# Two mixture-of-experts blocks around attention: a busy TensorE in the fronts, eight output buffers, gathers ahead of scatters, and a third DRAM accumulator

## The chip, the cores and the metric

The kernel runs on one NeuronCore of one Trainium2 chip. A time is the device time of one execution in microseconds (us). Three runs of the kernel before gave 1795.31, 1797.13 and 1798.61 us, median 1797.13. The profiled execution took 1800.1 us by the same clock; its span, from the first to the last instruction, is 1798.3 us, and all trace times count from the start of that span. Engines: PE is TensorE (PEld its weight loads), DVE VectorE, ACT ScalarE, POOL GpSimd, SP SyncE.

## The reference

The input x has 2048 tokens of 256 numbers. `LN` is a layer norm without gain or bias.

```
x = x + 0.5 * ffn(LN(x))
x = x + attention(LN(x))        # causal, 4 groups x 4 heads, head size 128, rotary positions
x = x + 0.5 * ffn(LN(x))

ffn:   score = softmax(x @ w_cls.T)              # 64 choices: 32 experts, 32 empty ones
       pick the 8 largest of score + bias; weights = their scores, normalised, times 1.5
       each expert takes at most 128 tokens:  y = (silu(x Wg) * (x Wu)) Wd
       out = sum of weight * y over the experts, times (1 + sum of the weights of the empty choices)
attention:  per head  s = q k^T, masked;  p = softmax(s);  r += (p v) Wo
```

All arithmetic is on 32-bit floats; in attention each operand is split in a high and a low part and a product is three matmuls.

## The kernel before, in words

Each part (`ffn`, `attention`, `ffn`) is one block in which every engine walks its own list of instructions and waits on semaphores. Tokens lie in 16 tiles of 128.

**The front of an ffn.** DVE takes the statistics of x and, with ACT, makes 16 normalised tiles `xn`. For q = 0..7 (two tiles each) PE transposes four 128x128 pieces (L423), ACT copies them out of PSUM (`evict`, L359), and PE makes the logits of the pair before with eight matmuls of 64 columns (L412). After all eight copies ACT runs `exponent(0)` and `exponent(1)` (L366), each on one half of the tokens; DVE's `choose(0)` and `choose(1)` (L549) surround them: row maximum, subtraction, the exponential, sum, division, eight largest, mask. Then PE ranks the chosen tokens of each expert (`rank`, L435 to L440), DVE marks slots, PE picks the token numbers, and `tok_index` is ready (L641). SP's queue meanwhile issues in this order: classifier weights, expert weights of the first four experts, the zero fill of both DRAM accumulators (L290), four stores of `xn`, the next four experts' weights, two stores of `score`. The DRAM rows written by the `xn` and `score` stores are what the gathers read.

**The experts.** For expert e, POOL gathers 128 rows (`gather`, L326), PE transposes them (`turn`), multiplies (`gate_up`), ACT applies silu, DVE the product, PE `down`, ACT scales by the weight into one of four buffers `ys` (`weigh`, L392), and POOL scatters the 128 rows with an addition in DRAM into accumulator `SUM_OF[e]` (`scatter`, L335). Two scatters into the same accumulator may not overlap, so `scatter` waits for the landing of the one before in its accumulator, and `weigh(e)` waits for the landing of scatter e - 4. `SUM_OF` alternates between 0 and 1, and the last two experts are both in 1. POOL issues 12 gathers and then alternates:

```
for e in range(E):
    scatter(e)
    if e + ROWS_IN < E:
        gather(e + ROWS_IN)
```

Weights of four experts (1.5 MB) are fetched at a time; SP issues fetch i when `gate_up` of expert 4(i - 2) is done. All 32 experts have their own place in SBUF.

**The end of an ffn.** SP waits until all scatters into accumulator 0 have landed and loads it in four quarters of 512 KB (L310), then the same for accumulator 1. DVE adds each of the 16 tiles of each accumulator, scaled by `factor`, to x (L688). In the second ffn, SP stores each quarter of x as soon as the last accumulator has been added to it.

**Attention.** `head_plan` and `opening_plan` write out one list of steps that all engines walk: `S` scores of 128 rows against a chunk of up to 512 keys (three matmuls, L1183; maximum on DVE, L1308), `E` its exponential with the row's partial sum (ACT, L1095), `N` the reciprocal of the row sum (DVE, L1322 and L1324), `T` transposes of probabilities (PE L1197, ACT L1102, DVE L1330), `V` the product with values (L1210), `O` and `R` the output projection (L1224, L1344), `X`/`Y` the projection and rotation of the next head's queries. Row block a covers rows 128a to 128a + 127; its last chunk is 128 wide where a is a multiple of 4. Four PSUM banks hold score chunks, so a chunk waits for the exponential of the chunk four before it.

Of the kernel before, what the change touches and what calls it, by code (L numbers as in the profile page):

```python
# [7 lines left out]
F32 = mybir.dt.float32  # L8
# [22 lines left out]
ROWS_IN, ROWS_OUT = 12, 4  # L31
FETCH = 4
SUMS = 2
SUM_OF = [0 if e % 2 == 0 and e < E - 2 else 1 for e in range(E)]
# [149 lines left out]
def ffn(nc, n, c, sem, x, x_loaded, w, out):  # L184
# [11 lines left out]
    with top:  # L196
# [8 lines left out]
        wgu = sb("wgu", [P, E, MC, 2 * FF], F32)  # L205
        wd = sb("wd", [P, E, M], F32)
# [15 lines left out]
        factor = sb("factor", [P, NT], F32)  # L222

# [29 lines left out]
        acc_zeroed = sem("acc_zeroed")  # L253
        fetched = [sem(f"fetched{i}") for i in range(E // FETCH)]
# [22 lines left out]
        def _(sp):  # L277
# [4 lines left out]
            def fetch(i):  # L282
                es = slice(i * FETCH, (i + 1) * FETCH)
                sp.dma_start(wgu[:, es].rearrange("p e c f -> p (e c) f"),
                             w["gate_up"][es].rearrange("e (c p) f -> p (e c) f", p=P)).then_inc(fetched[i], 16)
                sp.dma_start(wd[:, es], w["down"][es].rearrange("e p m -> p e m")).then_inc(fetched[i], 16)
# [32 lines left out]
        def _(pool):  # L319
# [22 lines left out]
            for e in range(ROWS_IN):  # L342
                gather(e)
            pool.wait_ge(acc_zeroed, 16 * SUMS)
            for e in range(E):
                scatter(e)
                if e + ROWS_IN < E:
                    gather(e + ROWS_IN)

        @block.scalar  # L350
        def _(act):
# [17 lines left out]
            nc.scalar.activation(small[:, 1, :], small[:, 0, :], ACT.Sqrt).then_inc(root_done, 1)  # L369
            act.wait_ge(cls_banked, 1)  # L370
# [8 lines left out]
            exponent(0)  # L379
# [22 lines left out]
        def _(pe):  # L402
            pe.wait_ge(w_loaded, 32)
# [68 lines left out]
            def gate_up(e):  # L472
# [5 lines left out]
                for half in range(2):  # L478
                    for ch in range(MC):
                        ins = pe.matmul(gu_bank[e % 2][:, half * CAP:(half + 1) * CAP],  # L480
                                        wgu[:, e, ch, half * FF:(half + 1) * FF], rows_t[:, e % 2, ch, :],
# [3 lines left out]
            def down(e):  # L485
                pe.wait_ge(act_ready, e + 1)
                if e >= 2:
                    pe.wait_ge(y_done, e - 1)
                pe.matmul(y_bank[e % 2], act_t[:, e % 2, :], wd[:, e, :], start=True, stop=True).then_inc(y_banked, 1)

            pick(0)
# [232 lines left out]

def chunk_no(a, ch):
# [9 lines left out]
def head_plan():  # L735
# [9 lines left out]
    def scores(a, nxt=0):  # L745
# [19 lines left out]
    def items(i, js):  # L765
        for m, j in enumerate(js):
# [7 lines left out]
            elif len(waiting["N"]) > 1:  # L774
# [89 lines left out]
def opening_plan():  # L864
# [14 lines left out]
    plan += [("N", (q,), 0) for q in range(NB)]  # L879
# [8 lines left out]
def attention(nc, c, ffn_signals, x, w, cos_dram, sin_dram):  # L888
# [17 lines left out]
    with top:  # L906
# [23 lines left out]
        inv_sum = sb("inv_sum", [P, ROWS], F32)  # L930
        early = ExitStack()
# [19 lines left out]
        r_added = sem("r_added")  # L951

# [100 lines left out]
        def _(act):  # L1053
            act.wait_ge(var_ready, 1)
            nc.scalar.activation(small[:, 1, :], small[:, 0, :], ACT.Sqrt).then_inc(root_done, 1)
            for q in range(NT // 2):
# [5 lines left out]
            def steps(plan, kind, hh, g, h):  # L1062
                for what, which, nxt in plan:
# [27 lines left out]
                    elif what == "E":  # L1091
                        a, ch = which
                        width = min(BW, (a + 1) * P - ch * BW)
                        act.wait_ge(max_ready, (hh + nxt) * ROWS + a + 1)
                        nc.scalar.activation(prob[(a // NB) % 2][:, a % NB, ch * BW:ch * BW + width],  # L1095
                                             score_bank(a, ch)[:, 0:width], ACT.Exp, bias=neg_max[:, a % STATS:a % STATS + 1],
# [14 lines left out]
        def _(pe):  # L1111
            for q in range(NT // 2):
# [12 lines left out]
            def steps(plan, kind, hh, g, h):  # L1125
                for what, which, nxt in plan:
# [38 lines left out]
                    elif what == "S":  # L1165
# [6 lines left out]
                        width = min(BW, (a + 1) * P - ch * BW)  # L1172
# [9 lines left out]
                        for m, (qi, ki) in enumerate(PAIRS):  # L1182
                            ins = pe.matmul(out, qt[:, qi, a * P:(a + 1) * P], kt[:, ki, ch * BW:ch * BW + width],  # L1183
# [47 lines left out]
        def _(dve):  # L1231
# [23 lines left out]
            def steps(plan, kind, hh, g, h):  # L1255
                for what, which, nxt in plan:
# [44 lines left out]
                    elif what == "S":  # L1301
# [3 lines left out]
                        width = min(BW, (a + 1) * P - ch * BW)  # L1305
# [9 lines left out]
                    elif what == "N":  # L1315
                        a, = which
                        st = a % STATS
                        n = a // NB + 1
                        row = (hh + nxt) * ROWS + a
                        dve.wait_ge(exp_done, (hh + nxt) * CHUNKS + chunk_no(a, n - 1) + 1)  # L1320
# [14 lines left out]
                    elif what == "R":  # L1335
# [4 lines left out]
                        if half == 0:  # L1340
                            dve.wait_ge(inv_ready, hh * ROWS + tt + NB)
# [60 lines left out]
```

## Time and profile before

| | |
|---|---|
| median of three runs | 1797.13 us |
| profiled execution, its own time | 1800.1 us |
| its span | 1798.3 us |
| first ffn | 8.1 to 199.4 us, first gather at 61.30 |
| attention | 199.7 to 1602 us |
| second ffn | 1603.3 to 1798.3 us, first gather at 1656.35 |
| PE / DVE / ACT / POOL busy, share of the span | 85% / 72% / 55% / 21% |

A timeline row gives start, duration, engine, line, operation, output <- inputs, shapes, the count of merged instructions, and in brackets how long the engine had been idle before it and on whom it waited. "SPq" rows are the issue of DMAs on SP's queue, not their transfer. A POOL row of DMA_INDIRECT is the time in which POOL writes the descriptors of one gather or scatter. In the chain of waits, a "DMA" piece runs from the start of the issue to the landing.

### The profile page before, as it was taken

The numbers are of one execution on the slowest core, as the hardware profiler recorded it, in microseconds if no ns is written. First come the engines' busy times: TensorE is split into PE (matmuls) and PEld (weight loads), VectorE is DVE, ScalarE is ACT, GpSimd is POOL, SyncE is SP. The second block draws the span as 40 slices with busy tenths as digits, with TensorE's granted clock in tenths as the row PEclk, the third lists the DMA queues.
The fourth block names the chain that finished last, engine by engine and source line by source line (L and its number), as shares of the span: only waits on it lengthen the run. The fifth ranks groups of instructions, "written<-read, shape, count | busy, mean of one in ns | idle before, by whom it ended". The sixth has DMA issues, their size and how long they took to land. (4 is left out here: it accounts for less than half of the span.)

```text
span 1798.3 us, 28561 instructions
## 1 busy us (share of the span) xinstructions
PE 1528.0 (85%) x8850; PEld 1266.6 (70%) x8850; DVE 1286.1 (72%) x3064; ACT 983.3 (55%) x2433; POOL 385.5 (21%) x323
## 2 busy tenths in 40 slices
PE   4664279999999999999999999999999999965761
PEld 4553268877877787778777878787777877755651
DVE  4521777878788778787778778888878787865413
ACT  2111166666666666666666666667666666641110
POOL 1466041120204020202040201203120202001763
PEclk9678599999999999999999999999999999985886
DMA  8476400000000000000000000000000000024866
GB/s 271 133 177 118 139 4 5 3 3 6 0 7 7 8 1 6 0 6 6 7 3 7 4 3 3 3 7 7 4 4 6 0 3 0 1 98 144 218 149 169
DMA packets 77152, 78.22 MB, mean 43 GB/s; under 512 B 8320, under 2 KB 74752, under 8 KB 76800
## 3 DMA queue, kind: packets, MB, share of 16 engines
q1 hardware_dynamic: 64768, 59.22, 10.4%
q0 software_dynamic: 12288, 17.83, 5.4%
q8 instruction: 46, 0.75, 0.2%
q14 instruction: 50, 0.41, 0.1%
HBM read 52.63 MB, written 24.41 MB: 43 GB/s over the span
## 5 line engine op out<-in xcount | busy, mean ns | idle before, releaser
L1210 PE MATMUL at_o<-at_pt,at_vv 128*128 128x512 f32 (+3 forms) x1920 | 516.0, 387 | 22.4 <-DVE at_pt L1330 20.0
L1102 ACT ACTIVATE at_pt<-at_t 128x512 fp32r<-128x512 f32 (+3 forms) x640 | 334.4, 533 | 331.1 <-PE at_t L1197 329.0
L1183 PE MATMUL at_s<-at_kt,at_qt 128*128 128x512 f32 (+3 forms) x1920 | 451.7, 371 | 23.7 <-ACT at_prob L1095 18.2
L1330 DVE TENSOR_TENSOR at_pt<-at_t,at_pt 128x512 fp32r<-128x512 f32 (+3 forms) x640 | 380.6, 606 | 102.4 <-ACT at_pt L1102 98.1
L1095 ACT ACTIVATE at_prob<-at_s,at_neg_max 128x512 f32<-128x512 f32 (+3 forms) x640 | 393.2, 629 | 44.3 <-DVE at_neg_max L1313 23.0
L1183 PEld LDWEIGHTS at_s<-at_kt,at_qt 128*128 128x128 f32 x1920 | 332.4, 189 | 106.3 <-ACT at_prob L1095 44.1
L1308 DVE TENSOR_REDUCE at_row_max<-at_s 128x1 f32<-128x512 f32 (+2 forms) x576 | 336.8, 617 | 30.6 <-PE at_s L1183 22.6
L1210 PEld LDWEIGHTS at_o<-at_pt,at_vv 128*128 128x128 f32 x1920 | 304.3, 190 | 58.0 <-issue 20.3
L1045 POOL TENSOR_TENSOR at_swapped<-at_swapped,at_sin 128x512 f32<-128x512 f32 x80 | 106.4, 1330 | 1100.5 <-ACT at_swapped L1072 1100.5
L1197 PE MATMUL at_t<-ident,at_prob 128*128 128x128 f32 x2176 | 336.5, 274 | 0.6 <-ACT at_prob L1095 0.6
L1197 PEld LDWEIGHTS at_t<-ident,at_prob 128*128 128x128 f32 x2176 | 255.2, 141 | 43.0 <-issue 1.1
L1095 ACT ACTIVATION_READ_ACCUMULATOR at_prob<-at_s,at_neg_max 128x1 f32 x640 | 135.4, 212 | 0.0
L1072 ACT ACTIVATE at_swapped<-at_s 64x512 f32<-64x512 f32 x160 | 94.8, 592 | 49.2 <-PE at_s L1144 45.3
L1224 PE MATMUL at_t<-at_wo,at_ot 128*128 128x256 f32 x768 | 108.0, 287 | 12.3 <-DVE at_ot L1334 10.8
L335 POOL DMA_INDIRECT ffn_acc_dram<-ffn_ys,ffn_tok_index x64 | 102.6, 1603 | 65.5 <-ACT ffn_ys L392 37.0
L1224 PEld LDWEIGHTS at_t<-at_wo,at_ot 128*128 128x128 f32 x768 | 99.0, 189 | 22.6 <-DVE at_ot L1334 15.4
L1344 DVE SCALAR_TENSOR_TENSOR x<-at_t,at_inv_sum,x 128x256 f32<-128x256 f32 x256 | 106.1, 477 | 7.3 <-PE at_t L1224 6.4
L326 POOL DMA_INDIRECT ffn_rows<-ffn_row_dram,ffn_tok_index x64 | 64.0, 1000 | 218.5 <-DVE ffn_tok_index L641 199.9
L1048 POOL TENSOR_TENSOR at_turned<-at_turned,at_swapped 128x512 f32<-128x512 f32 x80 | 108.3, 1353 | 10.1 <-DVE at_turned L1288 4.1
L392 ACT ACTIVATE ffn_ys<-ffn_lg,ffn_rows 128x256 f32<-128x256 f32 x64 | 30.3, 473 | 145.7 <-DMA ffn_acc_dram<-ffn_ys,ffn_tok_index 137.5
L1288 DVE TENSOR_TENSOR at_turned<-at_s,at_cos 128x512 f32<-128x512 f32 x80 | 55.2, 690 | 65.2 <-ACT at_swapped L1072 64.4
L1144 PE MATMUL at_s<-at_xt,at_wq 128*128 128x512 f32 x384 | 100.8, 398 | 0.2 <-DVE at_turned L1288 0.2
(143 smaller groups left out, 1342.5 us busy)
## 6 DMA issues: line engine op xcount, KB each, us to landing
ffn_wgu<-in_L_ffn_w_gate_up_dram SPq DMA_DIRECT2D x16, 1024.0 KB, 6.3
ffn_acc_dram<-zeros SPq DMA_DIRECT2D x4, 2176.0 KB, 15.2
ffn_wd<-in_L_ffn_w_down_dram SPq DMA_DIRECT2D x16, 512.0 KB, 8.5
ffn_acc<-ffn_acc_dram SPq DMA_DIRECT2D x16, 512.0 KB, 6.0
ffn_row_dram<-ffn_xn SPq DMA_DIRECT2D x8, 512.0 KB, 7.6
x<-in_L_attn_x_dram SPq DMA_DIRECT2D x4, 512.0 KB, 5.5
at_wq_raw<-in_L_attn_w_aq_dram SPq DMA_DIRECT2D x16, 128.0 KB, 2.1
at_wo_raw<-in_L_attn_w_ao_dram SPq DMA_DIRECT2D x16, 128.0 KB, 2.0
```

Source lines behind the costliest of these rows:

```text
L335: pool.indirect_dma_start(out=acc_dram[a], out_offset=bass.IndirectOffsetOnAxis(tok_index[:, e:e + 1], 0), in_=ys[:, e % ROWS_OUT, :], in_ ...
L1045: pool.tensor_tensor(swapped[:, r, :], swapped[:, r, :], sin[:, cs], ALU.mult).then_inc(x_sin, 1)
L1048: pool.tensor_tensor(turned[:, r, :], turned[:, r, :], swapped[:, r, :], ALU.add).then_inc(x_turned, 1)
L1095: nc.scalar.activation(prob[(a // NB) % 2][:, a % NB, ch * BW:ch * BW + width], score_bank(a, ch)[:, 0:width], ACT.Exp, bias=neg_max[:, a ...
L1102: nc.scalar.activation(pt[:, item_no(i, j) % SLOTS, 0, c0:], t_bank[bank_of(kind, (what, which))][:, c0:], ACT.Copy).then_inc(t_hi, 1)
L1183: ins = pe.matmul(out, qt[:, qi, a * P:(a + 1) * P], kt[:, ki, ch * BW:ch * BW + width], start=m == 0, stop=m == 2 and ch < i)
L1197: ins = pe.transpose(bank[:, r * P:(r + 1) * P], prob[i % 2][:, r, j * P:(j + 1) * P], c["ident"][:, :])
L1210: ins = pe.matmul(o_bank[:, c0:], vv[:, vi, j, :], pt[:, slot, pi, c0:], start=m == 0 and j == 0, stop=m == 2 and j == NB * (i + 1) - 1)
L1224: ins = pe.matmul(bank[:, t * M:(t + 1) * M], ot[:, oi, tt * P:(tt + 1) * P], wo[:, wi, :], start=m == 0, stop=m == 2)
L1308: ins = dve.tensor_reduce(out, score_bank(a, ch)[:, 0:width], AX, ALU.max, negate=n == 1)
L1330: dve.tensor_tensor(pt[:, slot, 1, c0:], t_bank[bank_of(kind, (what, which))][:, c0:], pt[:, slot, 0, c0:].bitcast(F32), ALU.subtract).the ...
L1344: ins = dve.scalar_tensor_tensor(x[:, tt + t, :], bank[:, t * M:(t + 1) * M], inv_sum[:, tt + t:tt + t + 1], x[:, tt + t, :], ALU.mult, AL ...
```

## The change

`ffn`:

- `SUMS` goes from 2 to 3 and `SUM_OF[e]` is e mod 3: three DRAM accumulators are zeroed, scattered into in turn, loaded back and added. The SBUF buffer `acc` grows by 16 KB a partition; in exchange only 24 experts' weights have a place (`RESIDENT`), and the last two fetches go to places of experts already done, with a wait on `y_banked`.
- `ROWS_OUT` goes from 4 to 8.
- POOL issues 10 gathers (`AHEAD`), then for each expert gather(e + 10) ahead of scatter(e).
- PE runs matmuls with no use (`keep_warm`, 128x512 bf16, results overwritten): 30 at the start, 12 and 26 ahead of the two waits for a mask, 8 ahead of `pick(0)`.
- ACT runs one exponential of one column right after the square root (`primed`), and `exponent(0)` after `evict(5)` instead of after `evict(7)`.

`attention`:

- 32 matmuls with no use at the start of PE's list, and the same one-column exponential on ACT.
- `N` is one step for four rows (a reduction of 128x4xn and a reciprocal of four columns) instead of four.
- Where a is a multiple of 4 and above 0, the last two chunks are 384 and 256 wide instead of 512 and 128.

```diff
-ROWS_IN, ROWS_OUT = 12, 4
+ROWS_IN, ROWS_OUT, AHEAD = 12, 8, 10
 FETCH = 4
-SUMS = 2
-SUM_OF = [0 if e % 2 == 0 and e < E - 2 else 1 for e in range(E)]
+RESIDENT = 24
+SUMS = 3
+SUM_OF = [e % SUMS for e in range(E)]
...
-        wgu = sb("wgu", [P, E, MC, 2 * FF], F32)
-        wd = sb("wd", [P, E, M], F32)
+        wgu = sb("wgu", [P, RESIDENT, MC, 2 * FF], F32)
+        wd = sb("wd", [P, RESIDENT, M], F32)
...
             def fetch(i):
                 es = slice(i * FETCH, (i + 1) * FETCH)
+                to = slice(i * FETCH % RESIDENT, i * FETCH % RESIDENT + FETCH)
+                if i * FETCH >= RESIDENT:
+                    sp.wait_ge(y_banked, (i + 1) * FETCH - RESIDENT)
...
-            for e in range(ROWS_IN):
+            for e in range(AHEAD):
                 gather(e)
             pool.wait_ge(acc_zeroed, 16 * SUMS)
             for e in range(E):
+                if e + AHEAD < E:
+                    gather(e + AHEAD)
                 scatter(e)
-                if e + ROWS_IN < E:
-                    gather(e + ROWS_IN)
...
             nc.scalar.activation(small[:, 1, :], small[:, 0, :], ACT.Sqrt).then_inc(root_done, 1)
+            nc.scalar.activation(primed[:, :], c["spare"][:, :], ACT.Exp, scale=0.0).then_inc(exp_primed, 1)
...
                 evict(q)
                 if q < 2:
                     normalize(ON_ACT[q + 2])
-            exponent(0)
+                if q == 5:
+                    exponent(0)
             exponent(1)
...
+            def keep_warm(n):
+                for _ in range(n):
+                    ins = pe.matmul(gu_bank[0][:, :], c["ident16"][:, :],
+                                    c["ones16"][:, :].unsqueeze(1).to_broadcast([P, 512 // P, P]), start=True, stop=True)
+                ins.then_inc(kept_warm, 1)
+
+            keep_warm(30)
...
             for h in range(2):
                 ts = slice(h * HALF, (h + 1) * HALF)
+                keep_warm((12, 26)[h])
                 pe.wait_ge(mask_ready, h + 1)
...
+            keep_warm(8)
             pick(0)
...
+def chunk_cols(a, ch):
+
+    i, edges = a // NB, [c * BW for c in range(a // NB + 1)] + [(a + 1) * P]
+    if a % NB == 0 and i:
+        edges[i] -= P
+    return edges[ch], edges[ch + 1]
...
-        while len(waiting["N"]) > 1:
+        while waiting["N"]:
             plan.append(waiting["N"].pop(0))
         waiting["E"] += [("E", (a, ch), nxt) for ch in range(a // NB + 1)]
-        waiting["N"].append(("N", (a,), nxt))
+        if a % NB == NB - 1:
+            waiting["N"].append(("N", (a // NB,), nxt))
...
                         if n > 1:
-                            dve.tensor_reduce(row_sum[:, st, 0:1], row_sum[:, st, 0:n], AX, ALU.add).then_inc(sum_part, 1)
-                            dve.wait_ge(sum_part, (hh + nxt) * (ROWS - NB) + a - NB + 1)
-                        dve.reciprocal(inv_sum[:, a:a + 1], row_sum[:, st, 0:1]).then_inc(inv_ready, 1)
+                            dve.tensor_reduce(block_sum[:, :], row_sum[:, at, 0:n], AX, ALU.add).then_inc(sum_part, 1)
+                            dve.wait_ge(sum_part, (hh + nxt) * (BLOCKS - 1) + i)
+                        dve.reciprocal(inv_sum[:, NB * i:NB * i + NB],
+                                       block_sum[:, :] if n > 1 else row_sum[:, at, 0]).then_inc(inv_ready, 1)
```

## Rows read from the trace of the kernel before

**Rows 1.** The page: granted TensorE clock in 40 slices, in tenths.
```profile
PEclk9678599999999999999999999999999999985886
```

**Rows 2.** Busy time by stretch: window, busy by engine, PEclk, DMA share, GB/s.
```profile
300.00:1580.00 1280.00, 1222.70 (x7205) 1011.56 (x7203) 1036.26 (x2345) 851.48 (x2124) 190.68 (x144) 1.00 0.01 4
...
1620.00:1625.00 5.00, 5.00 (x26) 5.00 (x26) 0.92 (x2) 1.29 (x3) 0.00 (x0) 0.50 1.08 383
...
1635.00:1640.00 5.00, 1.72 (x6) 0.88 (x7) 4.44 (x26) 0.42 (x1) 0.00 (x0) 0.50 0.21 33
```

**Rows 3.** Waits of PE, 300 to 1580 us: total us, times, longest.
```profile
PE at_o L1210 <- DVE at_pt L1330: 19.1, 21, 1.2
PE at_s L1183 <- ACT at_prob L1095: 17.3, 29, 0.8
PE at_t L1224 <- DVE at_ot L1334: 9.4, 24, 0.6
```

**Rows 4.** Timeline of POOL, the experts of the second ffn.
```profile
1656.35 1.35 POOL L326 DMA_INDIRECT ffn_rows<-ffn_row_dram,ffn_tok_index  x1 [145.96 <-DVE ffn_tok_index L641]
...
1671.86 1.62 POOL L335 DMA_INDIRECT ffn_acc_dram<-ffn_ys,ffn_tok_index  x1 [0.30 <-issue]
...
1700.37 0.99 POOL L326 DMA_INDIRECT ffn_rows<-ffn_row_dram,ffn_tok_index  x1 [0.30 <-issue]
1701.66 1.59 POOL L335 DMA_INDIRECT ffn_acc_dram<-ffn_ys,ffn_tok_index  x1 [0.30 <-issue]
...
1759.04 1.55 POOL L335 DMA_INDIRECT ffn_acc_dram<-ffn_ys,ffn_tok_index  x1 [0.31 <-issue]
...
1780.14 1.82 POOL L335 DMA_INDIRECT ffn_acc_dram<-ffn_ys,ffn_tok_index  x1 [6.06 <-DMA ffn_acc_dram<-ffn_ys,ffn_tok_index]
```

**Rows 5.** Waits, 1655 to 1798 us: total us, times, longest.
```profile
POOL ffn_acc_dram L335 <- ACT ffn_ys L392: 18.7, 12, 3.5
...
POOL ffn_acc_dram L335 <- DMA ffn_acc_dram<-ffn_ys,ffn_tok_index: 9.1, 2, 6.1
```

**Rows 6.** The chain that ended last: start, us, what (second ffn).
```profile
1701.66 8.80 DMA ffn_acc_dram<-ffn_ys,ffn_tok_index
...
1767.98 3.82 DMA ffn_acc_dram<-ffn_ys,ffn_tok_index
...
1772.53 6.88 DMA ffn_acc_dram<-ffn_ys,ffn_tok_index
...
1784.16 4.02 DMA ffn_acc<-ffn_acc_dram
```

**Rows 7.** Timeline, second ffn's front: PE and ACT.
```profile
1612.73 1.97 PE L423 MATMUL ffn_xt<-ident,ffn_xn 128*128 128x128 f32 x8 [4.99 <-DVE ffn_xn L541]
...
1629.48 3.51 PE L412 MATMUL ffn_lg<-ffn_wcls_t,ffn_xn_t 128*128 128x64 f32 x16
...
1631.63 0.63 ACT L366 ACTIVATE ffn_score<-ffn_biased 128x512 f32<-128x512 f32 x1
```

**Rows 8.** Timeline of PE and ACT, the same work in the first ffn.
```profile
34.34 2.00 PE L412 MATMUL ffn_lg<-ffn_wcls_t,ffn_xn_t 128*128 128x64 f32 x16
...
36.50 0.63 ACT L366 ACTIVATE ffn_score<-ffn_biased 128x512 f32<-128x512 f32 x1
```

**Rows 9.** Issues of DMAs: transfer, engine, count, KB each, median us to landing.
```profile
ffn_acc_dram<-zeros SPq DMA_DIRECT2D x4, 2176.0 KB, 15.2
```

**Rows 10.** Timeline, end of the second ffn.
```profile
1774.78 6.54 DVE L688 SCALAR_TENSOR_TENSOR x<-ffn_acc,ffn_factor,x 128x256 f32<-128x256 f32 x16 [10.93 <-DMA ffn_acc<-ffn_acc_dram]
...
1788.27 6.42 DVE L688 SCALAR_TENSOR_TENSOR x<-ffn_acc,ffn_factor,x 128x256 f32<-128x256 f32 x16 [6.95 <-DMA ffn_acc<-ffn_acc_dram]
```

**Rows 11.** Timeline, first gather of the first ffn, and start of attention.
```profile
61.30 1.41 POOL L326 DMA_INDIRECT ffn_rows<-ffn_row_dram,ffn_tok_index  x1 [53.64 <-DVE ffn_tok_index L641]
...
199.68 0.34 SPq L997 DMA_DIRECT2D at_cos<-in_cos_dram  x1
```

**Rows 12.** Timeline of ACT, the first exponential of attention.
```profile
252.84 1.28 ACT L1095 ACT_TABLE_LOAD   x1
```

More of the change, by code:

```diff
@@ L253, in ffn @@
         acc_zeroed = sem("acc_zeroed")
+        exp_primed = sem("exp_primed")
+        kept_warm = sem("kept_warm")
         fetched = [sem(f"fetched{i}") for i in range(E // FETCH)]
@@ L480, in gate_up @@
                         ins = pe.matmul(gu_bank[e % 2][:, half * CAP:(half + 1) * CAP],
-                                        wgu[:, e, ch, half * FF:(half + 1) * FF], rows_t[:, e % 2, ch, :],
+                                        wgu[:, e % RESIDENT, ch, half * FF:(half + 1) * FF], rows_t[:, e % 2, ch, :],
                                         start=ch == 0, stop=ch == MC - 1)
@@ L488, in down @@
                     pe.wait_ge(y_done, e - 1)
-                pe.matmul(y_bank[e % 2], act_t[:, e % 2, :], wd[:, e, :], start=True, stop=True).then_inc(y_banked, 1)
+                pe.matmul(y_bank[e % 2], act_t[:, e % 2, :], wd[:, e % RESIDENT, :], start=True, stop=True).then_inc(y_banked, 1)
+            keep_warm(8)
             pick(0)
@@ L773, in items @@
                 flush_exp(1 if m else 0)
-            elif len(waiting["N"]) > 1:
+            elif waiting["N"]:
                 plan.append(waiting["N"].pop(0))
@@ L878, in opening_plan @@
     plan += [("E", (q, 0), 0) for q in range(NB)]
-    plan += [("N", (q,), 0) for q in range(NB)]
+    plan += [("N", (0,), 0)]
     return plan
@@ L930, in attention @@
         inv_sum = sb("inv_sum", [P, ROWS], F32)
+        block_sum = sb("block_sum", [P, NB], F32)
+        primed = sb("primed", [P, 1], F32)
         early = ExitStack()
@@ L951, in attention @@
         r_added = sem("r_added")
+        exp_primed = sem("exp_primed")
+        kept_warm = sem("kept_warm")
         XG = BLOCKS * (1 + H)
@@ L1055, in _ @@
             nc.scalar.activation(small[:, 1, :], small[:, 0, :], ACT.Sqrt).then_inc(root_done, 1)
+            nc.scalar.activation(primed[:, :], c["spare"][:, :], ACT.Exp, scale=0.0).then_inc(exp_primed, 1)
             for q in range(NT // 2):
@@ L1111, in _ @@
         def _(pe):
+            for _ in range(32):
+                ins = pe.matmul(o_bank[:, :], c["ident16"][:, :],
+                                c["ones16"][:, :].unsqueeze(1).to_broadcast([P, NB, P]), start=True, stop=True)
+            ins.then_inc(kept_warm, 1)
             for q in range(NT // 2):
@@ L1171, in steps @@
                             pe.wait_ge(x_lo, n + 3)
[L1172 removed]
+                        k0, k1 = chunk_cols(a, ch)
+                        width = k1 - k0
                         n = chunk_no(a, ch)
@@ L1182, in steps @@
                         for m, (qi, ki) in enumerate(PAIRS):
-                            ins = pe.matmul(out, qt[:, qi, a * P:(a + 1) * P], kt[:, ki, ch * BW:ch * BW + width],
+                            ins = pe.matmul(out, qt[:, qi, a * P:(a + 1) * P], kt[:, ki, k0:k1],
                                             start=m == 0, stop=m == 2 and ch < i)
@@ L1315, in steps @@
                     elif what == "N":
[L1316 to L1320, printed above, removed]
+                        i, = which
+                        n = i + 1
+                        last = NB * i + NB - 1
+                        at = slice(NB * i % STATS, NB * i % STATS + NB)
+                        dve.wait_ge(exp_done, (hh + nxt) * CHUNKS + chunk_no(last, n - 1) + 1)
                         if n > 1:
-                            dve.tensor_reduce(row_sum[:, st, 0:1], row_sum[:, st, 0:n], AX, ALU.add).then_inc(sum_part, 1)
-                            dve.wait_ge(sum_part, (hh + nxt) * (ROWS - NB) + a - NB + 1)
-                        dve.reciprocal(inv_sum[:, a:a + 1], row_sum[:, st, 0:1]).then_inc(inv_ready, 1)
+                            dve.tensor_reduce(block_sum[:, :], row_sum[:, at, 0:n], AX, ALU.add).then_inc(sum_part, 1)
+                            dve.wait_ge(sum_part, (hh + nxt) * (BLOCKS - 1) + i)
+                        dve.reciprocal(inv_sum[:, NB * i:NB * i + NB],
+                                       block_sum[:, :] if n > 1 else row_sum[:, at, 0]).then_inc(inv_ready, 1)
                     elif what == "T":
```

16 lines of the change are left out of this document (9 added, 7 removed).

## The prediction

> **What bounds the kernel now.** I read the page first, then busy time by stretch, then the chain of waits for the last 195 us, then POOL's timeline. The slices of the granted clock dip at both ends [rows 1]: the two ffn parts differ from the middle. In attention PE is busy 1222.7 of 1280 us at the full clock [rows 2], so attention is bound by PE and can give back at most its idle time; its named waits are 19.1, 17.3 and 9.4 us over 15 heads [rows 3]. Each ffn has two stages. The front, until the first gather at 61.30 or 1656.35, is a chain of PE (transposes and logits), ACT (exponential) and DVE. Behind it the end is set by POOL and by scatters landing: POOL is at its issue rate in runs of three or four (0.30 + 0.99 for a gather, 0.30 + 1.59 for a scatter) and stalls between [rows 4], 18.7 + 9.1 us over 14 stalls [rows 5], and what ends the stalls is the landing of a scatter, 3.82 us alone, 6.88 beside other transfers and 8.80 at worst, beside a weight fetch [rows 6]. The 18.7 is put down to ACT, but those `ys` writes themselves waited for a landing.
>
> **The fronts.** In the second ffn PE works from 1612.73 without a gap, at half clock (0.50, that is 1.2 GHz), 5.00 of 5.00 us busy [rows 2, 7]. Sixteen logits matmuls take 3.51 us there and 2.00 us in the first ffn at 34.34, where the same row falls in the fast state [rows 7, 8]: 0.22 against 0.123 us each. If PE stays at 2.4 GHz, one q is 4 transposes (about 0.11 each by the same ratio, 0.45) and 8 matmuls (0.98), 1.43 us instead of 2.45 (from 1612.73 to 1629.48, 16.75 us, lie eight groups of transposes and six of logits; at 1.76 for a group of logits, 0.77 is left for one of transposes). The half of the logits that `exponent(0)` needs is then done after five groups of transposes and four of logits, 2.25 + 3.9 = 6.2 us, at 1618.9; DVE's maximum and subtraction add 1.5: `exponent(0)` at 1620.5 instead of 1631.63, since it has no table load ahead of it (1.28, as in [rows 12]) and stands behind `evict(5)`. Gain 11.1. The chain from there to the first gather, 1656.35 - 1631.63 = 24.7 us, is DVE in order with one 0.63 exponential and short PE steps; it moves as it is. The useless matmuls lie in PE's waits: the 26 ahead of the second mask are about 5.6 us at full clock (512 columns at 2.4 GHz, 0.213 each) in a wait of 8 us less the ranking. In the first ffn the 30 at the start run partly at half clock and end about when `xn` is ready; ACT's copy of the classifier weights waits behind them and I take 0.8 us off: 36.50 - 26.2 = 10.3.
>
> The cover that may go: SP's queue. DMA is saturated in the chain (share 1.08, 383 GB/s at 1620 to 1625) and falls to 33 GB/s from 1635 [rows 2]. A third fill is 2176 KB [rows 9], at 383 GB/s 5.8 us, so the queue empties at 1641 and the last `score` store, issued behind it, lands at about 1643 to 1645. The first gather could go at 1645.2. I take no loss; the bound is 0 to 3 us a front.
>
> **The experts.** Eight `ys` buffers take ACT's wait away (the scatter eight before has long landed), and with three accumulators a scatter waits for the one three before. POOL then runs at its issue rate: first gather 1.66, nine at 1.26 (the eleven between 1656.35 and 1671.86 take 1.26 each [rows 4]), 22 pairs at 0.30 + 0.99 + 0.30 + 1.59 = 3.18, and then scatters at 0.31 + 1.55 = 1.86. Scatter 30 is issued 1.66 + 11.3 + 70.0 + 8 x 1.86 = 97.8 us behind the first gather and lands 3.9 later, at 101.7. A landing may take 3 x 3.18 - 0.75 = 8.8 us before it stalls anything (0.75 is the time from a landing to the next issue: 1767.98 + 3.82 = 1771.80, next scatter 1772.53; 1772.53 + 6.88 = 1779.41, next 1780.14 [rows 4, 6]), and 8.80 is the worst now [rows 6]. With three in flight beside a fetch it may be more; six fetches a stage; I charge 2 us a stage, bounds 0 and 12 (six times 2).
>
> **The read-back.** This speaks against the change. Scatters 30 and 31 go to accumulators 0 and 1, so SP, which asks for accumulator 0 first, starts no load before scatter 30 has landed; now the first load and its 16 additions lie beside the last two scatters [rows 10]. From landing 30: 4.6 us for a first quarter (4.02 alone [rows 6], and scatter 31 is still in flight), 3 x 16 additions at 0.405 = 19.5 [rows 10], 0.3 between, and 3.6 for the last store (1798.3 - 1788.27 - 6.42). Six MB at 360 GB/s take 17.5 us, a little less than the additions. So the stage takes 101.7 + 28.0 = 129.7 us from the first gather against 1798.3 - 1656.35 = 141.95: 12.3 gained, 10.3 with the 2 us charged. First ffn, with no store: 101.7 + 24.4 + 0.3 = 126.4 against 199.68 - 61.30 = 138.4 [rows 11]: 12.0, so 10.0. The third accumulator alone costs 6.5 us a stage in additions, and the waiting for scatter 30 makes the first accumulator's 6.5 visible as well: 13 us a stage given for stalls of 27.8 - 14 x 0.3 = 23.6 us [rows 5] and the two gathers fewer ahead.
>
> **The moved fetches.** Fetch 6 and 7 now also wait for `down` of expert 3 and 7; they wait already for `gate_up` of 16 and 20, so nothing.
>
> **Attention.** The table load of 1.28 us ahead of the first exponential [rows 12] moves to where ACT waits anyway: 1.3. The 32 matmuls lie ahead of `xn`, in a wait of PE; what a faster clock gives in the opening is bounded by 0 and 4 us, and I take 0, because the opening is paced by the ACT, POOL, DVE loop of the rotation. Block sums take 9 reductions and 12 reciprocals a head off DVE, but the long wait of PE on DVE (0.9 us a head, in the 19.1 [rows 3]) has one `N` ahead of it before and after. The new widths let the exponential of a 384-chunk free its bank sooner at a = 4 and make the last reduction later at a = 8; I take 0.1 a head, 1.5 us; bounds -20 (half of the 45.8 us of the three rows) and +4. Together 2.8.
>
> **The sum.** 10.3 + 11.1 + 10.0 + 10.3 + 2.8 = 44.5 us. The profiled execution took 1800.1, so it would take 1755.6; the median of the runs is 3.0 below it, and the runs after should stand to their own profile likewise: I predict 1797.1 - 44.5, rounded to 1753.
>
> **A rule against it.** While PE was busy 5.00 of 5.00 us in transposes and 64-column matmuls, the clock stayed at 0.50 for the 17 us of this chain in the second ffn [rows 2, 7]. The Trainium skill (TensorE: Matmul & The Clock Gate, "PE-mode transpose") says that transposes do not count as busy time towards the full clock. Part 1 of that page, "The HAM clock gate", says that sustained matmuls release it; this trace disagrees with that for narrow matmuls mixed with transposes. By the first rule the chain would lose the clock that `keep_warm(30)` gave; that is the rival below.
>
> **Rivals.**
>
> *The clock falls inside the chain.* For: 17 us of such work never raised it. Against: in the first ffn it did rise under the same work, late (2.00 us at 34.34 [rows 8]). `exponent(0)` then starts behind `evict(5)` at about 1625.5 (6.1 gained), but PE ends the logits at 1633, runs 12 matmuls (5.1 at half clock) and the ranking, then 26 more (5.6), and is ready for the second mask at 1645.3, 5.3 late. A front gains 0.8; 20 us more in all: 1773.
>
> *Landings stay the pace.* Three scatters share what two had, each lands later, and the stalls of 23.6 less the last pair's 8.5 remain: 13 instead of 2 a stage, plus 22 to 26: 1778. For: 8.80 is already at the limit. Against: the scatters of the tail land in 3.82 us with two in flight [rows 6].
>
> *Block sums matter.* PE waits on DVE and ACT vanish by half or more: 18 us more gained, 1735.
>
> *Slower.* Each accumulating scatter slows the others by more than they overlap. The mean distance of scatters is now (1780.14 - 1671.86) / 31 = 3.49 us [rows 4], and the 13 us of read-back a stage is paid in any case. The forecast's is 2.8; 22 us a stage over 31 steps is 0.73, so the whole gain is gone at 3.55 a step, a mean landing of 3 x 3.55 - 0.75 = 9.9 us. If every landing took a third more than the 8.80 of [rows 6], 11.7, the step is 4.15: 19 us a stage worse than before, 1835.
>
> *It doesn't do what it says.* The third fill holds the `score` stores beyond the point where the indices are ready, 5 us a front: 1763.
>
> **Chances.** Forecast 0.50, clock falls 0.17, landings 0.13, block sums 0.10, slower 0.05, fill 0.05. The range leaves out the slower case and the far end of the block sums: 1735 to 1780. A change within 0.2% (3.6 us) could not be told from none. Faster 0.94, same 0.01, slower 0.05.
>
> **What would show it.** Right: granted clock 1.00 in the stretch of the logits and sixteen logits matmuls in about 2 us; first gather 11 us earlier behind the start of the ffn; POOL rows 3.18 apart with 0.30 idle; the last scatter less than 101 us behind the first gather; 48 additions in one run behind it. Wrong: landings above 9 us, idle of POOL on a DMA, PE's rank waiting on nothing while DVE waits for it, or DVE idle between the additions for a load.

## The result, and the profile after

The changed kernel takes 1751.6 us (median of 4 runs, 1749.0 to 1753.0), beside 1796.2 for the kernel before on the same chip: a ratio of 0.975, 95% interval 0.973 to 0.977. The forecast was 1753, range 1735 to 1780. The profiled execution took 1751.0, its span is 1749.3. By stages, from the starts of the rows that [rows 11] and the timelines give (us):

| stage | before | after | gained | forecast |
|---|---|---|---|---|
| first front, to the first gather | 61.3 | 50.2 | 11.1 | 10.3 |
| first experts and read-back | 138.4 | 127.8 | 10.6 | 10.0 |
| attention | 1403.6 | 1394.7 | 8.9 | 2.8 |
| second front | 53.1 | 47.3 | 5.8 | 11.1 |
| second experts and read-back | 141.9 | 129.4 | 12.6 | 10.3 |
| sum (the span) | 1798.3 | 1749.3 | 49.0 | 44.5 |

(Gains are taken before rounding.) Two stages missed by 5 to 6 us, in opposite directions: attention and the second front.

The page of the kernel after, the granted clock in 40 slices (before: [rows 1]):

```profile
PEclk9796799999999999999999999999999999997795
```

The second dip has hardly changed. The timeline of PE in the second front says why (start, us busy, instruction, count, idle before; compare [rows 7, 8]):

```profile
1572.68 6.63 PE L415 MATMUL ffn_gu<-ones,ident 128*128 128x512 bf16 x30 [1.31 <-PEq L934]
1579.25 0.34 PE L422 MATMUL ffn_lg<-ident,ffn_wcls_raw 64*128 64x64 f32 x2
1582.11 1.97 PE L440 MATMUL ffn_xt<-ident,ffn_xn 128*128 128x128 f32 x8 [2.53 <-DVE ffn_xn L560]
1584.01 1.94 PE L429 MATMUL ffn_lg<-ffn_wcls_t,ffn_xn_t 128*128 128x64 f32 x8
...
1598.87 1.97 PE L429 MATMUL ffn_lg<-ffn_wcls_t,ffn_xn_t 128*128 128x64 f32 x16
```

The thirty useless matmuls are over at 1579.3; PE then idles 2.53 us for `xn`, and eight logits matmuls take 1.94 us. Only at the very end do sixteen take that long. Busy time by stretch, with the granted clock (third value from the end, 1.00 for 2.4 GHz and 0.50 for 1.2 GHz), shows the step down and up:

```profile
1579.00:1581.00 2.00, 0.59 (x4) 0.20 (x2) 1.53 (x10) 1.12 (x2) 0.00 (x0) 1.00 0.92 259
1581.00:1583.00 2.00, 0.89 (x4) 0.89 (x5) 1.94 (x8) 1.73 (x5) 0.00 (x0) 0.71 1.05 366
1587.00:1597.00 10.00, 10.00 (x51) 10.00 (x50) 2.78 (x5) 3.21 (x6) 0.00 (x0) 0.50 1.09 386
1599.00:1601.00 2.00, 2.00 (x19) 1.87 (x18) 1.93 (x18) 0.60 (x1) 0.00 (x0) 1.00 1.08 381
```

In the first front the same instructions run at 2.4 GHz throughout. There the thirty useless matmuls start more slowly and take 8.35 us, so only 0.80 us of idle is left behind them:

```profile
17.60 1.09 PE L440 MATMUL ffn_xt<-ident,ffn_xn 128*128 128x128 f32 x8 [0.80 <-DVE ffn_xn L560]
20.39 1.00 PE L429 MATMUL ffn_lg<-ffn_wcls_t,ffn_xn_t 128*128 128x64 f32 x8
```

POOL's waits of the kernel after (total us, times, longest; before: [rows 5]):

```profile
POOL ffn_rows L333 <- DMA ffn_row_dram<-ffn_score: 42.5, 1, 42.5
POOL ffn_acc_dram L342 <- ACT ffn_ys L401: 2.5, 8, 0.4
POOL ffn_acc_dram L342 <- DMA ffn_acc_dram<-ffn_ys,ffn_tok_index: 1.5, 5, 0.3
```

No scatter waits for more than the issue gap of 0.3 to 0.4 us; the stalls of [rows 4, 5] are gone. The first line is the first gather of the first front: it waited last for a `score` store, behind the third fill. The end of the second ffn on POOL and DVE (before: [rows 10]):

```profile
1718.09 1.55 POOL L342 DMA_INDIRECT ffn_acc_dram<-ffn_ys,ffn_tok_index  x1 [0.30 <-issue]
1719.94 1.55 POOL L342 DMA_INDIRECT ffn_acc_dram<-ffn_ys,ffn_tok_index  x1 [0.30 <-issue]
```

```profile
1726.59 19.34 DVE L707 SCALAR_TENSOR_TENSOR x<-ffn_acc,ffn_factor,x 128x256 f32<-128x256 f32 x48 [19.01 <-DMA ffn_acc<-ffn_acc_dram]
```

The last scatter starts 100.0 us behind the first gather instead of 123.8, and 48 additions follow in one run: the first accumulator's 16 are no longer beside the scatters.

### The profile page after: what moved, and what is told of

It is laid out like the page before. It is cut to its first block and busy times, and to the rows that moved or that the text cites. A ratio compares the mean times of both kernels' runs of the same rounds, so it can differ in the third digit from the quotient of the medians.

```text
span 1749.3 us, 28497 instructions
## 1 busy us (share of the span) xinstructions
PE 1537.6 (88%) x9034; PEld 1258.3 (72%) x9034; DVE 1266.5 (72%) x2760; ACT 986.9 (56%) x2436; POOL 384.8 (22%) x323
## 5 line engine op out<-in xcount | busy, mean ns | idle before, releaser
L1221 PE MATMUL at_s<-at_kt,at_qt 128*128 128x512 f32 (+3 forms) x1920 | 446.1, 368 | 23.1 <-ACT at_prob L1128 17.8
L1077 POOL TENSOR_TENSOR at_swapped<-at_swapped,at_sin 128x512 f32<-128x512 f32 x80 | 106.3, 1329 | 1103.8 <-ACT at_swapped L1105 1103.8
L1262 PE MATMUL at_t<-at_wo,at_ot 128*128 128x256 f32 x768 | 106.4, 287 | 10.6 <-DVE at_ot L1374 10.6
L342 POOL DMA_INDIRECT ffn_acc_dram<-ffn_ys,ffn_tok_index x64 | 101.3, 1583 | 19.6 <-issue 15.5
L676 DVE COPY ffn_rows_t<-ffn_xt 128x256 f32<-128x256 f32 x64 | 27.2, 424 | 99.9 <-PE ffn_xt L486 99.6
```

Source lines behind the costliest of these rows:

```text
L342: pool.indirect_dma_start(out=acc_dram[a], out_offset=bass.IndirectOffsetOnAxis(tok_index[:, e:e + 1], 0), in_=ys[:, e % ROWS_OUT, :], in_ ...
L1077: pool.tensor_tensor(swapped[:, r, :], swapped[:, r, :], sin[:, cs], ALU.mult).then_inc(x_sin, 1)
L1262: ins = pe.matmul(bank[:, t * M:(t + 1) * M], ot[:, oi, tt * P:(tt + 1) * P], wo[:, wi, :], start=m == 0, stop=m == 2)
```

## The experiments

The kernel before took 1794 to 1795 us beside each group of these runs; by its ratio the change stands at 1749 to 1750. A stage's length is read from each run's own timeline.

**Two accumulators, all else kept.**

```diff
-SUMS = 3
-SUM_OF = [e % SUMS for e in range(E)]
+SUMS = 2
+SUM_OF = [0 if e % 2 == 0 and e < E - 2 else 1 for e in range(E)]
```

> The change with two accumulators in the order of before (the last two scatters on the second one), everything else kept, the eight output buffers too. Theory (the third accumulator is what ends the stalls, the buffers only move them from ACT to POOL): POOL now waits itself for the landing two scatters back; a landing above 2 x 3.18 - 0.75 = 5.6 us stalls, and they take 6.9 to 8.8 beside a fetch, so the stalls of 23.6 us a stage come back but for the last pair's, some 15 to 20, while the read-back gives 13 back: 2 to 7 us a stage slower than the change, 1756 to 1766. Rival (the eight buffers ended the stalls, the third accumulator only costs): last scatter still 101 to 105 us behind the first gather, read-back 13 less: 1726 to 1734.

Measured 1769.5 us, ratio 0.985 (0.983 to 0.986): 20 slower than the change, more than either theory gave, in the direction of the first. The last scatter starts 121.8 and 120.9 us behind the first gather (with three: 100.9 and 100.0), so the stalls that the third accumulator ends are 20.8 to 20.9 us a stage; the rest of the stage, the read-back, is 11.7 and 10.8 shorter with two. Its waits of POOL:

```profile
POOL ffn_acc_dram L342 <- DMA ffn_acc_dram<-ffn_ys,ffn_tok_index: 25.3, 10, 4.6
POOL ffn_acc_dram L342 <- ACT ffn_ys L401: 24.3, 17, 3.9
```

The second line is put to ACT, but with eight buffers ACT has long written `ys` when POOL starts: it is the other semaphore of the same wait, the landing two scatters back. (In the second ffn scatter 11 starts at 1685.13; its `ys` began at 1669.19, and scatter 9, issued at 1677.65, landed 6.72 us later, at 1684.37.)

**Four output buffers, three accumulators kept** (`ROWS_OUT` 4 for 8).

> The change with four output buffers instead of eight, three accumulators kept. ACT may write a result only when the scatter four before has landed. Theory (the third accumulator is what ended the stalls, the buffers only cover it): a scatter is issued every 3.18 us and has 4 x 3.18 less the 3 to 4 us that ACT's write is ahead of it, some 9 us, to land; a few stalls beside the fetches, last scatter 101 to 104 us behind the first gather instead of 100.9: 1750 to 1757. Rival (the buffers are needed too, ACT's result must be written more than one step ahead): ACT's ys writes wait in most experts, last scatter later than 110, 1768 or more.

Measured 1751.1, ratio 0.975 (0.972 to 0.978); last scatter 100.9 and 101.2 us behind the first gather, no stall. The first theory holds and was still too cautious: with three accumulators the buffers give nothing. With two, the eight buffers and the new order of gathers together take the last scatter from 123.8 to 121 or 122, 2 to 3 us; no run parts the two, and neither ends the stalls.

**No useless matmuls** (all `keep_warm` calls and attention's 32 taken out).

> The change without any of the matmuls that only keep PE busy, in both ffn and in attention. Theory (the full clock gives the fronts their gain): the logits of the second ffn run at half clock from start to end, sixteen of them in 3.5 us, exponent(0) 26 to 27 us behind the start instead of 22; of the 11.1 and 5.8 us gained in the fronts 8 and 4 go, attention's opening loses 1: 1763 to 1766. Rival (placing exponent(0) behind evict(5) and moving the table load gives most of it): 1752 to 1756.

Measured 1756.7, ratio 0.978 (0.976 to 0.979), 5 to 7 us slower than the change, just above the rival's 1752 to 1756. The first gather of the first ffn is at 56.2: 6.0 of the 11.1 us gained there come from the clock and 5.1 from the place of `exponent(0)` and the table load. In the second front nothing is lost: 46.2 us against 47.3, since the clock was low in both. Attention's opening with its first head takes 106.8 us, as before (107.0), against 105.7 in the change; but the nine other profiles with the change's opening spread from 104.8 to 106.3, so that by them it is anything from 0.5 to 2.0.

**Bridging the idle stretch in the second front.**

```diff
-            keep_warm(30)
+            keep_warm(30 if x_loaded is not None else 42)
```

> The change with 42 instead of 30 useless matmuls at the start of the second ffn (the first keeps 30), so that PE has no idle stretch of 2.8 us ahead of the transposes. Theory (the clock fell in that idle stretch and not because of the transposes and narrow matmuls): it stays at full clock through the chain, as it does in the first ffn, exponent(0) starts 16 to 18 us behind the ffn's start instead of 22.2 and the front takes 41 to 43 us instead of 47.3: 1744 to 1746 on the scale on which the change takes 1750. Rival (this kind of work lets the clock fall whatever was before it): 0.50 in the logits all the same, front 47 to 48 us, 1750.

Measured 1746.65, just above the theory's 1744 to 1746, ratio 0.9729 (0.9707 to 0.9751). The interval by itself does not set it apart from the change; the trace does. PE of this run, second ffn:

```profile
1573.16 9.22 PE L415 MATMUL ffn_gu<-ones,ident 128*128 128x512 bf16 x42 [1.31 <-PEq L934]
1582.32 0.33 PE L422 MATMUL ffn_lg<-ident,ffn_wcls_raw 64*128 64x64 f32 x2
1582.59 0.66 PE L440 MATMUL ffn_xt<-ident,ffn_xn 128*128 128x128 f32 x4
1587.22 1.00 PE L429 MATMUL ffn_lg<-ffn_wcls_t,ffn_xn_t 128*128 128x64 f32 x8
1592.35 1.96 PE L429 MATMUL ffn_lg<-ffn_wcls_t,ffn_xn_t 128*128 128x64 f32 x16
```

```profile
1583.00:1585.00 2.00, 1.32 (x11) 0.88 (x10) 2.00 (x7) 2.00 (x5) 0.00 (x0) 1.00 1.08 385
1589.00:1591.00 2.00, 2.00 (x21) 2.00 (x21) 1.35 (x2) 0.89 (x2) 0.00 (x0) 1.00 1.09 387
```

No idle ahead of the transposes, and the clock stays at 1.00; `exponent(0)` starts 17.9 us behind the ffn's start and the front takes 42.2 us, 5.1 less than the change's and 10.9 less than before. The three later profiles with 42 matmuls gave 42.1 each.

The change's 47.3 is one draw of several. Eight of these profiles have 30 matmuls in this place. In each PE idles 2.52 or 2.53 us ahead of the transposes and the clock falls within 2.5 us behind that, but it comes back at different points, and the front takes 44.8 to 49.4 us. In two of the eight it stays low through all the logits and part of the useless matmuls behind them, as here in the run with the last four scatters moved:

```profile
1595.47 3.51 PE L429 MATMUL ffn_lg<-ffn_wcls_t,ffn_xn_t 128*128 128x64 f32 x16
```

So the bridge is worth 2.6 to 7.3 us. What sets the point at which the clock comes back was not tried.

**The converse in the first front** (20 useless matmuls there instead of 30, 42 in the second).

> The change with 20 instead of 30 useless matmuls at the start of the first ffn, which leaves PE idle for some 3 to 4 us ahead of the transposes there, and 42 in the second. Theory (an idle stretch ahead of the chain is what drops the clock): the first ffn does now what the second did, a q of transposes and logits takes 2.45 us from some point on, exponent(0) starts at 29 to 31 us instead of 25.5 and the first gather at 53 to 56 instead of 49.8. Rival (the first front was safe for another reason, being at the start of the program): first gather at 49.8 all the same.

Measured 1757.2 in one run. PE of this run, first ffn:

```profile
8.19 5.89 PE L415 MATMUL ffn_gu<-ones,ident 128*128 128x512 bf16 x20 [8.19 <-PEq L97]
14.01 0.33 PE L422 MATMUL ffn_lg<-ident,ffn_wcls_raw 64*128 64x64 f32 x2
17.60 1.72 PE L440 MATMUL ffn_xt<-ident,ffn_xn 128*128 128x128 f32 x8 [3.26 <-DVE ffn_xn L560]
21.83 1.81 PE L429 MATMUL ffn_lg<-ffn_wcls_t,ffn_xn_t 128*128 128x64 f32 x8
```

```profile
16.00:18.00 2.00, 0.40 (x3) 0.40 (x4) 1.86 (x9) 1.99 (x5) 0.00 (x0) 0.98 1.07 375
18.00:20.00 2.00, 2.00 (x11) 1.70 (x9) 2.00 (x7) 1.72 (x5) 0.00 (x0) 0.50 1.09 387
```

An idle stretch of 3.26 us, and the front that was safe does what the second did: 0.50, `exponent(0)` at 30.1, first gather at 54.3. The cause is shown from both sides. Each of the two runs changes the number of useless matmuls together with the idle time, but the number alone does not decide: 30 hold the clock in the first front, where at most 1.2 us of idle follows them in any profile, and lose it in the second, where 2.5 us follows. (Of the 10 us between this run and the bridged one 4.6 are this front; most of the rest is a difference in attention, last section.)

**The two parts of attention, each undone alone.** Old chunk widths:

```diff
     i, edges = a // NB, [c * BW for c in range(a // NB + 1)] + [(a + 1) * P]
-    if a % NB == 0 and i:
-        edges[i] -= P
```

> The change with the old chunk widths (512, 512, 128 instead of 512, 384, 256 and so on) in attention, block sums kept. Attention got 8.9 us shorter, 0.48 a head. Theory (the block sums carry most, since the gain shows from 5 to 28 us into a head, where no width has changed): 1 to 3 us slower than the change, a head 0.1 to 0.2 longer. Rival (the widths carry it): 6 to 8 us slower, a head 0.4 to 0.5 longer.

And the sums and reciprocals row by row again, new widths kept:

```diff
-        if a % NB == NB - 1:
-            waiting["N"].append(("N", (a // NB,), nxt))
+        waiting["N"].append(("N", (a,), nxt))
...
-                            dve.tensor_reduce(block_sum[:, :], row_sum[:, at, 0:n], AX, ALU.add).then_inc(sum_part, 1)
+                            dve.tensor_reduce(row_sum[:, st, 0:1], row_sum[:, st, 0:n], AX, ALU.add).then_inc(sum_part, 1)
```

> The change with the sums and reciprocals row by row again (16 N steps a head instead of 4), the new chunk widths kept. With the old widths a head took 80.9 us, 0.22 more than the change's 80.67, and the head of before takes 81.15. Theory (block sums and widths each carry about half, independent of each other): a steady head 80.9 us, 0.25 longer, attention 3 to 4.5 us longer: 1753 to 1754.5 on the scale on which the change takes 1750. Rival (the gain of both is one wait that goes only when both are done, or the block sums give nothing and the widths all): 0 to 1 us or 7 to 9 us.

Measured 1757.9, ratio 0.978 (0.976 to 0.979), and 1754.4, ratio 0.976 (0.974 to 0.979): the old widths as slow as their rival said, the row sums within their theory. But the whole times answer poorly. Of the 8.6 us between the profiles of the old widths and of the change, 2.2 are the clock in the second front and 2.2 lie in two heads of the kind described in the last section. The same steady head in four kernels answers well. Each row is one head: its stretch, then busy us (and count) of PE, PEld, DVE, ACT, POOL. Before:

```profile
387.79:468.94 81.15, 78.15 (x466) 64.73 (x465) 65.97 (x152) 53.95 (x138) 10.30 (x8) 1.00 0.01 3
```

Old widths, block sums:

```profile
365.54:446.43 80.89, 78.04 (x465) 64.76 (x465) 64.13 (x131) 54.02 (x138) 10.28 (x8) 1.00 0.01 3
```

New widths, row sums:

```profile
364.55:445.45 80.90, 77.86 (x465) 64.80 (x465) 65.84 (x152) 53.89 (x138) 10.29 (x8) 1.00 0.01 3
```

The change, both:

```profile
364.37:445.01 80.64, 77.72 (x466) 64.78 (x465) 64.07 (x131) 53.91 (x138) 10.30 (x8) 1.00 0.01 3
```

0.26 for the block sums, 0.25 for the widths, 0.51 for both: they add. The other steady heads of these profiles agree (81.13 to 81.17, 80.85 to 80.92, 80.90 to 80.96, 80.64 to 80.70 us). The block sums take 21 instructions and 1.8 us off DVE and 0.15 of idle off PE; the widths show as 0.29 us less PE busy with as many matmuls. Why matmuls over the same columns are shorter in sum is open: their ends are modelled in the trace, and no run here split it.

**Three ways to shorten the rest.** The third fill behind the score stores:

```diff
-            for a in range(SUMS):
-                sp.dma_start(acc_dram[a]...
+            fill(0)
+            fill(1)
...
                 sp.dma_start(token_rows[:, hs, M:ROW], score[:, hs, 0:E]).then_inc(score_stored, 16)
+            fill(2)
```

> The change with the third zero fill issued behind the two score stores on SP instead of ahead of the xn stores. Theory (in the first ffn the fill holds the second score store, for which the first gather waits): first gather at 48.8 to 49.2 instead of 50.2, the second front unchanged or 0 to 0.5 shorter: 1 to 1.5 us faster, 1748.5. Rival (the fill now shares the DMA engines with the first gathers, or holds fetches 2 on): POOL idle ahead of the first scatter, experts stage 1 to 3 us longer: 1750 to 1753.

Measured 1749.9, ratio 0.975 (0.973 to 0.977): the same as the change, so the theory's 1 to 1.5 us are not there. The first gather of the first ffn starts at 50.55, but `exponent(0)` was also 0.8 later there; from it to the first gather are 24.24 us, against 24.69 in the change and 24.2 in the other runs with the useless matmuls, most of which have the fill in its first place. So the fill cost 0.5 us in that one execution and nothing in the others.

The last four scatters on the second and third accumulator:

```diff
-SUM_OF = [e % SUMS for e in range(E)]
+SUM_OF = [e % SUMS if e < E - 4 else 1 + e % 2 for e in range(E)]
```

> The change with the last four scatters on the second and third accumulator in turn, so that the first one is complete after scatter 27 and is loaded and added (4.8 and 6.7 us) beside the last scatters. Theory (the first accumulator's waiting for scatter 30 costs its 6.5 us of additions a stage): 5 to 6.5 us a stage, 1738 to 1741. Rival (its load beside the last four scatters slows their landings beyond 5.6 us, where two in turn begin to stall): scatter 31 lands 2 to 4 us later and the gain is 2 to 3 a stage, 1745 to 1747.

Measured 1746.3, ratio 0.972 (0.970 to 0.974): the rival's size. Read-back 6.9 and 6.4 us shorter, last scatter 4.9 and 4.4 us later, so a stage gains 2.0. Its POOL, second ffn:

```profile
1715.46 1.55 POOL L342 DMA_INDIRECT ffn_acc_dram<-ffn_ys,ffn_tok_index  x1 [0.31 <-issue]
1717.93 1.55 POOL L342 DMA_INDIRECT ffn_acc_dram<-ffn_ys,ffn_tok_index  x1 [0.92 <-DMA ffn_acc_dram<-ffn_ys,ffn_tok_index]
1723.76 1.84 POOL L342 DMA_INDIRECT ffn_acc_dram<-ffn_ys,ffn_tok_index  x1 [4.27 <-DMA ffn_acc_dram<-ffn_ys,ffn_tok_index]
```

Scatter 29, issued at 1715.46 beside the first accumulator's load, lets scatter 31 go only at 1723.76.

The accumulators read back in the order third, first, second, in which their last scatters are issued (`for a in (2, 0, 1)` on SP and DVE):

> The change with the accumulators loaded and added in the order third, first, second, the order in which their last scatters (29, 30, 31) are issued. Theory (the read-back waits for scatter 30 where it could start at scatter 29, and no scatter waits for another through this): the first load 1.9 us earlier a stage, scatters 30 and 31 still 1.86 apart, a stage 1.5 to 1.9 us shorter: 3 to 4 us in all, 1746.5 on the scale on which the change takes 1750. Rival (the load beside scatters 30 and 31 slows their landings by as much, as in the run with the last two on two accumulators): the additions idle before the second accumulator and the gain is under 1 us, 1749.

Measured 1745.9, ratio 0.9726 (0.9712 to 0.9739). The stage is 1.5 us shorter in the first ffn and 0.3 in the second; the rest of this ratio lies mostly in a second front 1.0 us shorter by itself. That is about half the theory's size, and the 0.3 is less than the 1.6 us by which this stage varies between the profiles without the new order (129.4 to 131.0).

**Together.** Bridge, fill and load order:

> The change with 42 useless matmuls at the start of the second ffn, the third fill behind the score stores, and the accumulators in the order third, first, second. Expected: 5.0 from the second front, 0.5 from the fill in the first, 2 to 4 from the order: 1740 to 1743, the fastest yet or level with the last one of this call. Rival: the fill behind the score stores now lands beside the first gathers, since the second front is shorter, and takes 1 to 2 back.

Measured 1745.0, ratio 0.9721 (0.9708 to 0.9735), slower than the expected 1740 to 1743: in the second ffn the load order gained nothing against the change (129.7 us against 129.4). Bridge, fill and the last four scatters on two accumulators:

> The same with the last four scatters on the second and third accumulator in turn in place of the load order. That alone gave 3.6 us (last scatter 4.5 later, read-back 7 shorter), so 1750 - 5.0 - 0.5 - 3.6 = 1741; if waiting for the landing is worth more than the order is, within 1 us of the other one.

Measured 1742.2 us where 1741 was expected, ratio 0.9705 (0.9692 to 0.9719): the fastest, 53 us below the kernel before and some 8 below the change. In its second ffn the additions stand so:

```profile
1713.94 3.25 DVE L712 SCALAR_TENSOR_TENSOR x<-ffn_acc,ffn_factor,x 128x256 f32<-128x256 f32 x8 [14.48 <-DMA ffn_acc<-ffn_acc_dram]
1718.16 3.26 DVE L712 SCALAR_TENSOR_TENSOR x<-ffn_acc,ffn_factor,x 128x256 f32<-128x256 f32 x8 [0.96 <-DMA ffn_acc<-ffn_acc_dram]
1723.22 12.88 DVE L712 SCALAR_TENSOR_TENSOR x<-ffn_acc,ffn_factor,x 128x256 f32<-128x256 f32 x32 [1.80 <-DMA ffn_acc<-ffn_acc_dram]
```

Sixteen of the 48 are done by 1721.4, beside the last scatter, which started at 1717.0.

## Why the prediction was right, and where it missed

That the total came within 1.4 us is partly luck, of two kinds; the range needed neither. Two misses of about 5 and 6 us nearly cancelled, and what was left, with 2.3 more than forecast in the second experts, made the gain in the profiles 49.0 us instead of 44.5. And the forecast took 3.0 us off the profiled time, since the median before lay that far below its own profile; the change's median lies 0.6 above its own.

*The first front.* 10.3 forecast, 11.1 measured, by the mechanism named. A q (two tiles' transposes and logits) takes 1.28 us where 1.43 was worked out.

*The second front* is the step that failed: "If PE stays at 2.4 GHz". The premise held in the first front and not here, and the rival "the clock falls inside the chain" came true in half: `exponent(0)` started 6.1 us earlier, as that rival said. But PE was not 5.3 late for the second mask: the clock was back from about 1599, and the second ranking started at 1610.3 with its mask ready at 1609.4, 0.9 late. So the front gained 5.8 and not 0.8. In the two profiles in which the clock stayed low longest PE was 2.7 us late and the front took 49.4, a gain of 3.7: even there the rival was too dark. And the rival's cause was wrong as well: it is not this kind of work that loses the clock, but PE's idle 2.53 us ahead of it. The forecast laid the thirty matmuls "in PE's waits" and never compared their length, 6.6 us at full clock, with the wait of the second front, 9.4 us from 1572.68 to 1582.11. With 42, so without the idle time, the worked-out numbers come in: `exponent(0)` 17.9 us behind the start (17.2 forecast), the front 10.9 shorter (11.1).

In the bridged run the granted clock stayed at 1.00 from 1583 to 1605. In this kernel the mixture of transposes and 64-column matmuls both held the clock and, in the second front, was the work under which it rose. The rule cited against the change, of the Trainium skill (TensorE: Matmul & The Clock Gate, "PE-mode transpose"), is that transposes do not count as busy time; if it decided here, the clock would have fallen in the bridged run too, and it did not. The Trainium skill (same page, "HAM oscillation — how this bites in real kernels") describes a PE throttled again in a wait ahead of each burst of matmuls; the experiments on the two fronts agree with that as the cause.

*The experts.* POOL's arithmetic held: scatter 30, forecast 97.8 us behind the first gather, starts 98.2 behind it in the second ffn (1718.09 - 1619.91). The 2 us a stage charged for landings were not needed. One reason given did not hold: ACT still waits for landings with eight `ys` buffers, 23.4 and 20.1 us a stage, but it does so ahead of POOL, and POOL loses nothing by it. "Landings stay the pace" fell: with three in flight nothing stalled, and the run with two gives the price of each half of the trade, 20.8 to 20.9 us of stalls ended for 10.8 to 11.7 of read-back; the forecast had 23.6 and 13. (That rival's own sum was loose: 23.6 less 8.5 leaves 15.1 us of stalls, not 13.)

*The read-back.* 28.0 forecast from the landing of scatter 30. Taking that landing 3.9 behind its start again, 1722.0, the first addition at 1726.59 is the 4.6 behind it that was worked out, and the end at 1749.3 is 27.3: the 0.7 is in the additions, 19.34 for the three accumulators, and in the store.

*Attention*, 2.8 forecast, 8.9 measured: the terms were mis-sized one by one. The table load, 1.3, gave nothing that shows: without the useless matmuls the opening with the first head is 0.2 us shorter than before (106.8 and 107.0), and what ACT waits for there was not looked at. The clock in the opening, taken as 0, gave about 1. Block sums, taken as nothing because the long wait has one `N` ahead of it, gave 0.26 a head, and widths, 0.1, gave 0.25. Over 16 heads the two are 8.2 of the 8.9 us. The reading error was to look only at the named waits of [rows 3]: the long ones are the same length after (PE of the kernel after, 300 to 1552 us):

```profile
PE at_o L1248 <- DVE at_pt L1370: 19.7, 21, 1.2
PE at_s L1221 <- ACT at_prob L1128: 17.1, 30, 0.8
```

What went in the steady head is mostly PE's own busy time, 0.43 us, with 0.08 of idle. The rival of 18 us from block sums fell too.

*The third fill* was put at 0 with a bound of 3 us a front; it cost 0.5 in one front of one execution, and nothing in the other profiles.

## What to carry to other kernels

Size work that keeps PE busy by the wait that it has to fill, separately at each place where it is used, and read the result in the duration of a known matmul just behind it: 30 matmuls filled one wait and left 2.5 us of another, and that cost 5 us in the change's profile and 2.6 to 7.3 over all eight. When a transfer chain is limited by landings, price the extra accumulator as stalls ended less read-back added (here 21 less 11 us a stage), and look whether its read-back can start beside the last transfers without slowing them. Small edits in a steady loop are judged by one iteration, which agreed here within 0.12 us over all profiles with the same attention, and not by the whole time.

## What the runs showed of the hardware that was not expected

The same loss of clock sits in attention, in the heads at the first two of its three changes of K and V. One such head took 97.1 us in the profile of the change and 101.4 in that with 20 useless matmuls, with the same code there. The timeline of PE in the slower one:

```profile
576.26 0.44 PE L1221 MATMUL at_s<-at_kt,at_qt 128*128 128x384 f32 x1 [1.83 <-issue]
578.91 1.65 PE L1221 MATMUL at_s<-at_kt,at_qt 128*128 128x384 f32 x5 [2.22 <-issue]
```

```profile
574.00:576.00 2.00, 0.42 (x4) 0.22 (x2) 1.50 (x5) 0.47 (x2) 0.00 (x0) 1.00 0.03 8
576.00:578.00 2.00, 0.44 (x1) 0.19 (x1) 0.33 (x1) 0.00 (x0) 0.00 (x0) 0.93 0.06 12
580.00:582.00 2.00, 2.00 (x10) 1.81 (x10) 1.09 (x3) 0.42 (x1) 0.00 (x0) 0.50 0.00 0
```

PE twice waits for nothing that the trace names (the change has one such wait of 2.2 us per such head and keeps its clock at 1.00), and the clock drops to 0.50 for some 7 us behind it. These two heads vary from 97 to 101.5 us between the profiles, which is most of what attention varies by (1393 to 1401 us in the profiles with the change's own attention) and more than the edits there are worth. What the wait is was not tried.

The granted clock of the first microseconds can't be trusted: in the run without useless matmuls it reads 1.00 from 20 to 28 us while 12 instructions fit in 2 us, where 21 do at full clock. The duration of a known matmul is the better witness.
